# One decoder block with 16 experts on one core: VectorE's order within a slot, smaller additions in the loop, paired bias products, and an unrolled TensorE loop

## The diff under test

Six things are changed.

1. VectorE's order in a slot. It was gate(n), low half(n-1), glu(n), index(n). It is now gate(n), index(n-1), glu(n), low half(n-1).
2. Bias products. `BEX` holds the biases twice, in partitions 0 to 63 and again in 64 to 127, and so do the selectors. In `far_steps` the bias products of two slots are issued next to each other, one on the upper and one on the lower half of the array's rows, into different banks: the two of 256 columns ahead of `c_down(n)`, the two of 512 columns ahead of `c_gu(n+4)`. The products of the first 32 slots keep all 128 rows (the selector is then 0.5). In every slot the bias product stands ahead of the waits for the slot's rows and for the low half, no longer behind them.
3. TensorE's loop over slots 32 to 71 is written out by Python.
4. GpSimd's addition in a slot covers one tile (128x256), no longer a half (128x512), and ScalarE weighs one tile. So tiles 0 to 11 are combined during the slots, where it was 0 to 23. Behind the last slot GpSimd has halves 7, 9, 11 and 13 (eight additions of 128x512) and VectorE has 12 tiles (24 multiply-adds); before it was two additions of 128x512 and two of 128x256 on GpSimd, and 10 multiply-adds on VectorE.
5. SP's loads and stores follow that: during the slots it issues eleven loads of halves and three stores, before it was twelve and seven. Five loads and the other stores come behind its last load of rows. The second load into a buffer waits for the sums of the half that was in it, VectorE's too.
6. ScalarE's weighing stands ahead of its small DMA for the slot after next, no longer behind it. The tables for the selectors take one dependent step less each.

```diff
-TAB1_STEPS, TAB2_STEPS = 16, 21
+TAB1_STEPS, TAB2_STEPS = 15, 20
...
-POOL_HALVES, POOL_TILES = [12], [31]
-DVE_TILES = [26, 27, 28, 29, 30]
+DVE_TILES = [12, 13, 16, 17, 20, 21, 24, 25, 28, 29, 30, 31]
...
-POOL_ADDS = [(2 * (a // 2), 2) for a in range(0, len(COMB), 2)] + [(2 * h, 2) for h in POOL_HALVES] + \
-    [(i, 1) for i in POOL_TILES]
+POOL_ADDS = [(i, 1) for i in range(len(COMB) // 2)] + [(14, 2), (18, 2), (22, 2), (26, 2)]
...
             def y_load(h):
                 g = h * 2 // GT
                 if h >= YBUF:
-                    sp.wait_ge(s["f_p"], 2 * (h - YBUF) + 2)
+                    summed(h - YBUF)
...
-                if n >= 66 and n % 2 == 0:
-                    store((n - 66) // 2)
-                if n in (67, 69):
-                    y_load(YBUF + (n - 67) // 2)
-                if n in (75, 76):
-                    y_load(YBUF + 2 + n - 75)
-            store(7)
-            store(8)
+                if n >= 68 and n % 4 == 0:
+                    store((n - 68) // 4)
+                if n in (70, 74):
+                    y_load(YBUF + (n - 70) // 4)
+                if n == 77:
+                    y_load(YBUF + 2)
+            store(3)
+            y_load(11)
             y_load(12)
+            store(4)
             y_load(13)
-            store(9)
+            store(5)
             y_load(14)
             y_load(15)
-            for h in range(10, HALVES):
+            for h in range(6, HALVES):
                 store(h)
...
+            def bias(out, n, half, at, width):
+                if half is None:
+                    pe.matmul(out, OHT[:, ds(n, 1)].broadcast_to([P, P]), BEX[:, at:at + width], start=True, stop=False)
+                else:
+                    h = slice(half * (P // 2), (half + 1) * (P // 2))
+                    pe.matmul(out, OHT[h, ds(n, 1)].broadcast_to([P // 2, P]), BEX[h, at:at + width],
+                              start=True, stop=False)
+
+            def gu_biases(n, k):
+                for h in range(2):
+                    bias(gu_bank(n + h, k + h), n + h, h, 0, F)
+
+            def c_gu(n, k, t, e, biased=False):
                 out = gu_bank(n, k)
+                if not biased:
+                    bias(out, n, None if isinstance(n, int) and n < EARLY else 0, 0, F)
                 pe.wait_ge(XTIN[k], 16 * (t + 1))
-                pe.matmul(out, selector(n), BEX[:, 0:F], start=True, stop=False)
...
+            def down_biases(n):
+                pe.wait_ge(s["cy_r"], n)
+                for h in range(2):
+                    bias(YP[h][:, 0:D], n + h, h, F, E)
+
+            def c_down(n, q, e, biased=False):
+                if not biased:
+                    if not isinstance(n, int) or n >= 2:
+                        pe.wait_ge(s["cy_r"], n - 1)
+                    bias(YP[q][:, 0:D], n, None if isinstance(n, int) and n < EARLY else 0, F, E)
                 pe.wait_ge(s["cgl_r"], n + 1)
-                pe.matmul(YP[q][:, 0:D], selector(n), BEX[:, F:F + E], start=True, stop=False)
...
                 c_tg(n + 1, 1)
-                c_down(n, 0, four % NEXP)
-                c_gu(n + 4, k, u + 1, four // NEXP ** 2 % NEXP)
+                down_biases(n)
+                c_down(n, 0, four % NEXP, True)
+                gu_biases(n + 4, k)
+                c_gu(n + 4, k, u + 1, four // NEXP ** 2 % NEXP, True)
                 c_tg(n + 2, 0)
-                c_down(n + 1, 1, four // NEXP % NEXP)
-                c_gu(n + 5, k + 1, u + 1, four // NEXP ** 3)
+                c_down(n + 1, 1, four // NEXP % NEXP, True)
+                c_gu(n + 5, k + 1, u + 1, four // NEXP ** 3, True)
...
-            with pe.Fori(EARLY // IN, (NSLOT - 7) // IN) as t:
+            for t in range(EARLY // IN, (NSLOT - 7) // IN):
                 far_steps(t * IN, t * 2, 0, t)
                 far_steps(t * IN + 2, t * 2 + 1, 2, t)
...
+            def slot(n, k, t, first=False):
+                c_gate(n, k % 2, k)
+                if not first:
+                    c_index(n - 1, (k - 1) % IN, t if k else t - 1)
+                c_glu(n, k % 2)
+                if not first:
+                    c_gl(n - 1, (k - 1) % 2)
```

More of the change, by code:

```diff
@@ L214, in build_decoder @@
         OHT = old(8, P // 2, F16)
+        HOT = old(1200, P)
         TAB = old(72, 2 * P, I32)
@@ L472, in _, with summed @@
             y_t = y_rows.rearrange("(i p k) d -> p i k d", k=TOPK, p=P)
+            def summed(h):
+                tiles_h = (2 * h, 2 * h + 1)
+                added = [a for a in range(2 * len(POOL_ADDS)) if POOL_ADDS[a // 2][0] in tiles_h]
+                if added:
+                    sp.wait_ge(s["f_p"], added[-1] + 1)
+                sums = [a for a, i in enumerate(DVE_TILES) if i in tiles_h]
+                if sums:
+                    sp.wait_ge(s["f_r"], sums[-1] + 1)
             def y_load(h):
@@ L1050, in _ @@
                 c_y(n - 2, (n - 2) % IN, (n - 2) // IN)
+                if n in COMB:
+                    weigh(COMB.index(n))
                 if n + 2 < NSLOT:
@@ L1418, in c_tg @@
                 mm.then_inc(s["ctg_mm"], 1)
-            def c_down(n, q, e):
-                if not isinstance(n, int) or n >= 2:
-                    pe.wait_ge(s["cy_r"], n - 1)
+            def down_biases(n):
+                pe.wait_ge(s["cy_r"], n)
+                for h in range(2):
+                    bias(YP[h][:, 0:D], n + h, h, F, E)
[4 more added lines that the diff above has]
+                    bias(YP[q][:, 0:D], n, None if isinstance(n, int) and n < EARLY else 0, F, E)
                 pe.wait_ge(s["cgl_r"], n + 1)
-                pe.matmul(YP[q][:, 0:D], selector(n), BEX[:, F:F + E], start=True, stop=False)
                 for c in range(DC):
@@ L1532, in biases @@
             def biases():
-                dve.wait_ge(s["bex_in"], 16)
-                br = BRAW[0:2 * NEXP, 0:F + E]
-                bx = BEX[0:2 * NEXP, :]
+                dve.wait_ge(s["bex_in"], 32)
+                br = BRAW[:, 0:F + E]
+                bx = BEX[:, :]
                 dve.memset(SMALL[:, 10:11], 1.0)
-                dve.memset(BEX[2 * NEXP:4 * NEXP, :], 0.0)
-                dve.memset(BEX[4 * NEXP:8 * NEXP, :], 0.0)
+                for h in range(2):
+                    ins = dve.memset(BRAW[4 * NEXP * h + 2 * NEXP:4 * NEXP * (h + 1), 0:F + E], 0.0)
+                ins.then_inc(s["bex_0"], 1)
+                dve.wait_ge(s["bex_0"], 1)
                 dve.tensor_scalar(br[:, 0:F], br[:, 0:F], GUS / ONE, None, ALU.mult)
@@ L1856, in marks @@
                 link(dve.tensor_scalar(DIAG, ID16[:, :], CW[:, 0, 0:1], None, ALU.mult))
-                for v in range(2):
-                    link(dve.tensor_scalar(CW[:, 8 + v], IOTA[:, :], CW[:, 0, 0:1], ONE, ALU.is_equal, ALU.mult))
+                hots = HOT.rearrange("p (h a e) -> p h a e", h=2, e=NEXP)
+                dve.memset(hots[:, :, 2:4], 0.0)
+                for h in range(2):
+                    ins = dve.tensor_scalar(hots[:, h, 0:2], IOTA[:, :].unsqueeze(1).broadcast_to([P, 2, NEXP]),
+                                            CW[:, 0, 0:1], ONE, ALU.is_equal, ALU.mult)
+                link(ins)
             def copies(first, wide, rows, hot):
@@ L1989, in _ @@
             logits_7, slots_7 = s3_logits(GROUPS - 1, 1, B - 1), s3_slots(GROUPS - 1, 1)
-            for n in range(EARLY):
-                c_gate(n, n % 2, n % IN)
-                if n:
-                    c_gl(n - 1, (n - 1) % 2)
-                c_glu(n, n % 2)
-                c_index(n, n % IN, n // IN)
+            def slot(n, k, t, first=False):
[3 more added lines that the diff above has]
+                c_glu(n, k % 2)
+                if not first:
+                    c_gl(n - 1, (k - 1) % 2)
+            for n in range(EARLY):
+                slot(n, n % IN, n // IN, n == 0)
                 if n == 1:
```

61 lines of the change are left out of this document (22 added, 39 removed).

## The computation

```python
x = x + attn(_layernorm(x), ...)       # a recurrence over time
x = x + xattn(_layernorm(x), ctx, ...) # 16 heads, 77 keys
x = x + ffn(_layernorm(x), ...)        # 16 experts, each token goes to 2

# ffn, for 4096 tokens of width 256
logits = xt @ Wg.T + bg
top_vals, top_idx = top_k(logits, 2)
rw = softmax(top_vals)
gu = xt @ Wgu[e] + bgu[e]              # 256 -> 512
gate, up = gu[..., ::2], gu[..., 1::2]
gate, up = minimum(gate, 7.0), clip(up, -7.0, 7.0)
gated = (up + 1.0) * gate * sigmoid(1.702 * gate)
out_e = gated @ Wd[e] + bd[e]          # 256 -> 256
out = sum over the token's two experts of rw * out_e
```

## Where the time went without the edit

| | |
|---|---|
| median of three runs | 654.6 us |
| the profiled execution's own time | 660.17 us |
| its span (first to last instruction) | 658.4 us |
| PE busy | 544.1 us (83%) |
| DVE busy | 472.1 us (72%) |
| POOL busy | 369.8 us (56%) |
| ACT busy | 345.6 us (52%) |
| mean granted clock of TensorE | 0.936 |

### Profiler output for the unedited kernel

How to read it: one execution, slowest core, us unless ns; L and a number is a source line. 1 busy time by engine, 2 the same in 40 slices (tenths; PEclk the granted TensorE clock), 3 DMA queues, 4 the chain that set the end, 5 groups by cost and what they waited for, 6 DMA issues and landing times.

```text
span 658.4 us, 12900 instructions
## 1 busy us (share of the span) xinstructions
PE 544.1 (83%) x3216; PEld 295.2 (45%) x3217; DVE 472.1 (72%) x1311; ACT 345.6 (52%) x746; POOL 369.8 (56%) x467
## 2 busy tenths in 40 slices
PE   1895978858879897888898869899779999899972
PEld 0584734523425252625252525556345566454531
DVE  4677725885567778687768686887877777788862
ACT  3862673265677675767675331443223434566642
POOL 4758260252846767677767460437553333588854
PEclk9997997969999799899799789999999999999976
DMA  9913000009500101010101013434685444997761
GB/s 309 323 58 25 0 6 0 1 6 322 157 0 7 66 1 65 6 65 1 64 1 66 9 57 57 81 85 134 162 185 121 90 111 96 217 232 174 193 186 64
DMA packets 93677, 62.66 MB, mean 95 GB/s; under 512 B 68595, under 2 KB 78967, under 8 KB 93497
## 3 DMA queue, kind: packets, MB, share of 16 engines
q1 hardware_dynamic: 74232, 44.04, 25.4%
q0 software_dynamic: 6864, 16.86, 8.1%
q10 hardware_dynamic: 12528, 1.14, 2.0%
HBM read 27.97 MB, written 25.56 MB: 81 GB/s over the span
## 4 chain that ended last, share of the span: by engine, by line
PE 44%; DVE 22%; issue 11%; ACT 9%; POOL 8%; DMA 4%; ACTq 1%; DVEq 0%; POOLq 0%; SPq 0%
PE bank L1269 6%; PE bank L1285 4%; PE bank L1083 4%; ACT AR L881 3%; DVE AR L1694 3%; POOL X L756 3%; PE bank L1072 3%; POOL y_rows L735 2%; PE bank L1299 2%; PE bank L1410 2%; PE bank L1407 2%; PE bank L1408 2%; PE bank L1110 2%; PE bank L1130 2%; DVE AR L1966 2%
## 5 line engine op out<-in xcount | busy, mean ns | idle before, releaser
L735 POOL DMA_INDIRECT y_rows<-AR,CST x79 | 80.3, 1017 | 109.1 <-ACT AR L981 66.6
L970 ACT ACTIVATE AR<-AR 128x256 f32<-128x256 f32 x79 | 32.7, 414 | 105.5 <-DVE AR L1959 102.5
L692 POOL DMA_INDIRECT xs_rows<-AR,SLOT x64 | 63.3, 988 | 35.8 <-issue 19.5
L613 POOL TENSOR_TENSOR W<-STG,W 128x512 f16<-128x512 f32 (+1 forms) x48 | 55.3, 1157 | 48.7 <-ACT W L784 47.0
L881 ACT ACTIVATE AR<-bank 104x1024 f32<-104x1024 f32 (+1 forms) x48 | 48.4, 1021 | 36.3 <-PE bank L1253 36.3
L1694 DVE RECIPROCAL AR<-bank 128x512 f32<-128x512 f32 x16 | 53.7, 3353 | 18.3 <-PE bank L1269 18.3
L1975 DVE TENSOR_TENSOR AR<-bank,AR 128x256 f16<-128x256 f32 x79 | 33.5, 424 | 43.2 <-ACT AR L974 43.2
L1682 DVE TENSOR_REDUCE MX<-bank 128x8 f32<-128x616 f32 x64 | 48.4, 793 | 18.9 <-PE bank L1218 18.6
L1417 PE MATMUL bank<-ID,AR 128*128 128x128 f32 x158 | 33.5, 294 | 21.3 <-DVE AR L1970 19.8
L1269 PE MATMUL bank<-AR,VCUR 104*32 104x512 f32 (+1 forms) x256 | 38.2, 701 | 8.8 <-ACT AR L881 5.5
L1966 DVE SCALAR_TENSOR_TENSOR AR<-AR 128x256 f32<-128x256 f32 x79 | 41.4, 524 | 0.1
(11 more groups left out here) (259 smaller groups left out, 1427.4 us busy)
## 6 DMA issues: line engine op xcount, KB each, us to landing
W<-in_wexp SPq DMA_DIRECT2D x16, 768.0 KB, 5.1
AR<-y_rows SPq DMA_DIRECT2D x12, 512.0 KB, 4.7
X<-in_x SPq DMA_DIRECT2D x4, 1024.0 KB, 12.0
out<-X SPq DMA_DIRECT2D x16, 256.0 KB, 2.8
CST<-y_rows SPq DMA_DIRECT2D x4, 512.0 KB, 5.0
CST<-in_cst SPq DMA_DIRECT2D x1, 1309.0 KB, 8.5
CST<-xs_rows ACTq DMA_DIRECT2D x79, 1.0 KB, 2.0
y_rows<-AR,CST POOLq DMA_INDIRECT x79
```

What stands on the lines that cost most here:

```text
L613: pool.tensor_tensor(w[:, 1], STG[:, q], w[:, 0], ALU.subtract).then_inc(s["w_split"], 1)
L692: pool.indirect_dma_start(xs_rows, bass.IndirectOffsetOnAxis(ap=SLOT[:, par, k, j:j + 1], axis=0), RB[:, par, j, :], None, bounds_check=XS ...
L735: pool.indirect_dma_start(y_rows, bass.IndirectOffsetOnAxis(ap=NIX[:, k:k + 1], axis=0), CY[:, k, :], None, bounds_check=TOPK * NTOK - 1, ...
```

## A guess before measuring

TensorE was taken to bound slots 31 to 52, a circle through VectorE and ScalarE slots 55 to 72. The terms -6 - 5 - 8 - 2 + 10 = -11 us, from 654.6, gave 643.6, range 634 to 652.

## Measured

Faster: a run takes 1.3% less time than it did.

The changed kernel takes 646.86 us (median of four, 646.31 to 647.52), the kernel before on the same chip 655.49 (653.43 to 656.45): ratio 0.9873 [0.9844, 0.9902], a gain of 8.6 us. Forecast were 643.6 and a range of 634 to 652.

A forecast was written before the change was run, and what follows sets the result against it.

The forecast's parts named there:

- VectorE's order, -6: Slots 0 to 30: glu no longer waits behind the high half; -6 us (0 to -11).
- The pairs, part of -5: Slots 31 to 52: a pair of bias products costs what one costs, sparing TensorE 0.16 us a slot.
- rival 2: TensorE gains nothing: halves don't overlap beside 128-row products, straight code is no faster; 647.6 us, chance 0.11.
- The loop, the other part: Slots 31 to 52: writing out TensorE's loop removes branch and counters, at most 0.12 us a slot, taken as 0.06.
- The combining stage, -8: Slots 55 to 72: less waiting and hold-up in VectorE's circle, 2.5 us a slot; -8 us.
- TensorE's 2.31: Slots 55 to 72: TensorE's time in a slot, counted among what stays in the forecast 2.5 us.
- Rival 1: The combining stage keeps its 2.9 us a slot, transfers or scatters setting the pace; 651.6 us, chance 0.15.
- The five slots, -2: Five slots behind the combining stage: the same 0.44 us a slot, stalls on transfers unchanged; -2 us (0 to -4).
- The tail, +10: Behind the last slot: more additions and multiply-adds, VectorE's standing still while GpSimd adds; +10 us.
- side by side: Tail: the case of GpSimd's additions and VectorE's multiply-adds running at the same time, +7.2 us instead of +10.9.
- Rivals 3 and 4: 3: low half before products slows every slot, 659.6, chance 0.08; 4: tail side by side, slots give more, 636.6, chance 0.12.
- Rival 5: Slots 31 to 52: all of the 0.12 us a slot is the loop's; 642.3 us, chance 0.1 inside the forecast's.

The follow-up runs named there:

- e2: The changed kernel with VectorE's old order in a slot (gate, low half of the slot before, glu, index); 664.24 us, ratio 1.013 to the kernel before.
- e6: The changed kernel with single 128-row bias products and the additions, tiles, loads and stores of the kernel before; 645.15 us, ratio 0.9844.
- after: The changed kernel with all six edits, against the kernel before; 646.86 us, ratio 0.9873.
- e1: The changed kernel with every bias product alone on all 128 rows, no pairs, loop still written out; 645.88 us, ratio 0.9883.
- e5: The changed kernel with the bias products from slot 32 on unpaired, each alone on 64 rows; one run, 659.75 us.
- e3: As e1, but TensorE's slots 32 to 71 are a hardware loop of four slots again; 641.81 us, ratio 0.9802.
- e8: The kernel before with only TensorE's loop over slots 32 to 71 written out; one run, 653.93 us.
- e4: The changed kernel with the additions, VectorE's tiles and SP's loads and stores of the kernel before; 647.26 us, ratio 0.9875.
- e7: As e1, but VectorE does all 20 tiles of the tail and GpSimd has no additions there; 642.46 us, ratio 0.9797.
- e9: As e7, but VectorE pauses once in the tail until GpSimd has issued the last scatter; 641.05 us, ratio 0.9755.

## Review

### Why the prediction was near, and where it was wrong

*The total* was near, in part by luck: 643.6 forecast and 646.86 measured, -11 forecast and -8.6 in the medians, -12.9 in the profiled executions. In these the errors of the terms nearly cancel: 3.0 too little from slots 0 to 30, 2.8 too little from the five slots and 1.2 too much cost in the tail stand against 4.5 too much from the pairs and the loop and 1.7 too much from the combining stage.

*VectorE's order, -6: mechanism right, size off.* Measured -9.0 in the trace, and e2 puts all of it on the order. The term "about 0.12 a slot for 24 slots" should have been 0.24: TensorE's wait for `CGD` fell from 13.0 to 4.1, and TensorE never waits for the low half in its new place. The order is worth more than this term: e6 gives it 14.0 in the layer against the kernel before, e2 17.8 against after; what it gives behind slot 30 stands under the other stages.

*The pairs, part of -5: wrong.* The step "a pair costs what one costs" failed. The earlier trace rows show pairs that follow pairs; in the slots each pair stands between products on all rows, and the step there and back costs 0.105 each, 0.21 for a wide or a narrow pair. A pair itself costs what one costs, as I read. It was rival 2's way of ending ("the halves don't overlap beside 128-row products") with another cause: they overlap, and the switch eats it. e1 and e5 show it.

*The loop, the other part: a term of 0.06 that is 0.08 in the kernel before and 0 with the new order.* e3 and e8 show both. Loop and order were priced apart and are not independent. What gained in slots 31 to 52 was 0.093 a slot from order, loop and the bias products' earlier place together (2.586 to 2.493), of which the pairs took 0.07 back.

*The combining stage, -8: 2.587 a slot for 2.5, -6.3.* The place was right (VectorE's circle, with glu held up by the addition), the sum of its parts not: "In the circle VectorE loses 0.42 (high half) and half to all of 0.49". The hold-up moved to the next operation with two SBUF inputs and grew with it (e4). The order is worth 0 there with wide additions and 0.15 with narrow ones, the narrow additions 0.21 in the old order and 0.36 in the new. The forecast's 2.5 also stood on "TensorE's 2.31", the pairs' saving; in fact TensorE is busy all through this stage, at 2.59 with the pairs, where its own pace is 2.55, and at 2.54 and 2.55 without them (e7, e1), where it is 2.49. So hardly anything was left to gain from VectorE's circle. With the loop e3 takes 2.60, so the pairs' cost in this stage is only roughly read. Rival 1, that transfers or scatters hold 2.9, is refuted: the stage went to 2.59, and to 2.54 in e7, while the DMA share rose from 0.81 to 0.87, where the prediction had it not rise.

*The five slots, -2: -4.8.* Sized as the stage ahead of them; in fact they run at TensorE's own 2.49, since their stalls went too. Left "as they are" was the failing step; which of the earlier edits freed the transfers there, I did not separate (e2 has 2.79, e4 2.89, after 2.49, so order and narrow additions both count).

*The tail, +10: +8.8, right for VectorE and wrong for GpSimd.* "By glu's row they stand still while GpSimd adds" holds: 1.48 for 0.4. The step "then the rest goes one after the other: 12 x 0.4 + 8 x 1.28" failed: the multiply-adds are held by the additions, but add hardly anything to them. Eight additions take 11.2 us beside nine multiply-adds (8 x 1.35 = 10.8 without), 6.9 more than GpSimd's 4.3 before, which is the 7.2 of "side by side". The rest of the +8.8 is that they start 5.7 us behind the last `c_down`, at 628.33, where it was 3.8: the last scatter took 3.56. So two errors nearly cancelled: the 2.8 by which the chosen +10 exceeds 7.2 was not paid, and 1.9 for the late start was missing in the sum. The last load "ready at +12, hidden" came at +12.3 and was not hidden: VectorE waited 0.88 for it. VectorE ends last, at 640.13, GpSimd at 639.45.

*Rivals 3 and 4.* The low half directly in front of the products costs nothing to speak of (slots 31 to 52 are at 2.493 with it, 0.02 above the 2.47 of the products alone), and the tail ran side by side for GpSimd, not for VectorE. Rival 5 priced the loop at 0.12 a slot; it was 0.08 in the kernel before (e8) and is nothing with the new order (e3).

**Left open.** Which part of the 12.9 us between the profiled executions is chance beside the 8.6 of the medians; why TensorE loses 0.28 at a turn of the loop in the kernel before and nothing in e3; why the last scatter is held and the one ahead of it is not; and what the weighing's new place and the tables' shorter chain did, which no run takes back alone.

### What to carry to other kernels

Before halving products on the array, count the changes between row counts: each cost 0.1 us here, so by these numbers (an estimate) halves pay only in runs of several pairs, not one pair between full products. Where an instruction of one engine holds up those of another, look at which operation is ready while it runs; moving a wait away merely hands the hold-up to the next operation unless the holding time itself is made shorter. The hold-up need not go both ways: in the tail VectorE's multiply-adds took 1.48 instead of 0.4 beside the additions, which lost next to nothing themselves. And price edits to one circle together: the loop cost 0.08 us a slot in the kernel before and nothing with the new order, and the order gained 0.15 a slot in the combining stage with narrow additions and nothing with wide ones.

### What the runs showed of the hardware that I had not expected

- A step between products on 128 and on 64 rows: 0.105 us at the granted clock of 1.00 (e5 against e1, 0.419 for four).
- VectorE's multiply-adds, two inputs from SBUF, back to back held GpSimd's last indirect DMA for as long as they ran: 3.56 us in after and 13.48 in e7, where one takes 0.97 to 0.99 alone; one pause of 1.5 us ended that (e9). The one ahead of it, under the same multiply-adds, took 1.21 (e7).
- When both engines have such work queued they alternate one instruction each, and only one of them pays: 1.48 for a multiply-add of 0.4, 1.41 for an addition (8.46 for six in after), 1.35 with VectorE idle (2.70 for two).
- An operation on one column is held as well: 1.25 us on the mean for one that takes 0.21 (e4).
